# The last causal attention: two batches of a query tile computed together in halves of the TensorE array

**Trace summary.** The page is one execution under the profiler, slowest core; times in us unless marked ns, Lnnn a source line. Parts: engine busy times, 40 slices in busy tenths (PEclk is TensorE's granted clock), DMA queues, the critical chain, the costliest instruction groups (busy, mean ns, idle before and its releaser), DMA issues.

```text
span 653.0 us, 7117 instructions
## 1 busy us (share of the span) xinstructions
PE 404.0 (62%) x2268; PEld 234.0 (36%) x2269; DVE 447.1 (68%) x1094; ACT 266.5 (41%) x541; POOL 59.7 (9%) x32
## 2 busy tenths in 40 slices
PE   5894656567030426962256661995297699966997
PEld 3122444142020323331254551653132466764332
DVE  0987978979989658979755999995846365642000
ACT  2002135446540143541024663870653547552554
POOL 0000722010040000020000001550000000000000
PEclk9997555859565656966576997898788779985999
DMA  9900000000000000000000000000000000000001
GB/s 350 375 2 0 1 0 1 2 1 0 1 1 0 0 1 0 2 1 1 0 0 1 1 0 0 0 0 3 1 0 2 0 2 0 1 2 0 1 13 24
DMA packets 7342, 12.82 MB, mean 20 GB/s; under 512 B 4112, under 2 KB 4112, under 8 KB 6928
## 3 DMA queue, kind: packets, MB, share of 16 engines
q1 hardware_dynamic: 7312, 12.45, 5.1%
HBM read 11.84 MB, written 0.59 MB: 19 GB/s over the span
## 4 chain that ended last, share of the span: by engine, by line
PE 36%; DVE 27%; ACT 5%; issue 5%; DVEq 1%; POOL 0%; POOLq 0%; ACTq 0%
PE ps L1503 5%; PE ps L1776 5%; PE ps L1521 4%; DVE SA L1136 4%; DVE SA L1259 3%; PE ps L1890 3%; PE ps L1909 2%; DVE SA L1137 2%; PE ps L1481 2%; DVE SA L1139 2%; PE ps L1687 2%; PE ps L1899 1%; PE ps L1678 1%; DVE st L748 1%; PE ps L1839 1%
## 5 line engine op out<-in xcount | busy, mean ns | idle before, releaser
L475 ACT ACTIVATE G<-ps,weights_sb 128x384 f32<-128x384 f32 x96 | 50.2, 577 | 41.3 <-PE ps L1506 31.5
L1481 PE MATMUL ps<-weights_sb,X 128*128 128x128 f32 x63 | 15.2, 425 | 66.4 <-DVE X L768 66.4
L1503 PE MATMUL ps<-XF,weights_sb 64*128 64x384 f32 x192 | 47.6, 580 | 0.3 <-DVE st L1091 0.3
L1687 PE MATMUL ps<-weights_sb,SA 128*128 128x128 f32 x54 | 11.6, 370 | 56.3 <-DVE SA L1139 56.3
L443 ACT ACTIVATE T<-XC 128x384 f32<-128x384 f32 x27 | 13.9, 520 | 76.6 <-DVE XC L749 76.5
L1521 PE MATMUL ps<-G,weights_sb 128*64 128x384 f32 x192 | 41.7, 513 | 1.8 <-ACT G L475 1.8
L1776 PE MATMUL ps<-G 128*128 128x360 f32 x96 | 34.6, 503 | 12.8 <-POOL G L407 12.3
L1750 PE MATMUL ps<-parts,ring 128*128 128x72 bf16 (+1 forms) x288 | 28.2, 251 | 13.9 <-DVE G L1253 12.5
L1481 PEld LDWEIGHTS ps<-weights_sb,X 128*128 128x128 f32 x63 | 12.5, 224 | 67.9 <-issue 44.7
L1469 DVE TENSOR_TENSOR H<-ps,H 128x384 f32<-128x384 f32 x3 | 1.7, 558 | 51.2 <-PE ps L1528 51.2
L919 DVE TENSOR_TENSOR gam<-gam,digit_values 128x864 bf16<-128x864 bf16 (+1 forms) x30 | 31.5, 1096 | 0.0
(11 more groups left out here) (400 smaller groups left out, 992.7 us busy)
## 6 DMA issues: line engine op xcount, KB each, us to landing
gam<-gammaT SPq DMA_DIRECT2D x2, 2048.0 KB, 13.0
G<-edges SPq DMA_DIRECT2D x2, 1024.0 KB, 11.7
weights_sb<-weights SPq DMA_DIRECT2D x1, 1385.0 KB, 15.9
weights_sb<-weights SPq DMA_DIRECT2D x1, 955.5 KB, 13.2
weights_sb<-weights SPq DMA_DIRECT2D x1, 900.0 KB, 12.0
weights_sb<-weights SPq DMA_DIRECT2D x1, 867.0 KB, 12.2
out<-H SPq DMA_DIRECT2D x6, 96.0 KB, 1.8
XF<-xT SPq DMA_DIRECT2D x1, 512.0 KB, 4.1
```

Of the source, the lines that this page charges most:

```text
L475: nc.scalar.activation(held_hidden(n, b), hidden_bank(n, b), func, bias=bias[:, j:j + 1]).then_inc(g_ready[m], 1)
L1481: last = nc.tensor.transpose(ps[:, c, j * P:(j + 1) * P], blk(src, BC * c + j), ident)
L1503: last = MM(hidden_bank(n, b), w(w1, own[b])[:, j * P:(j + 1) * P], XF[own[b], at], start=True, stop=gate is None)
L1687: last = MM(ps[:, c, j * P:(j + 1) * P], x[:, at:at + P], m, start=i == 0, stop=i == len(pairs) - 1)
```

**Timings so far.**

| what | before |
| --- | --- |
| median of 3 runs | 657.17 us (656.01 to 657.37) |
| profiled execution's own time | 654.84 us |
| its span in the trace | 653.0 us |
| mean granted TensorE clock | 0.777 |
| TensorE matmul busy | 404.0 us (62%) |
| VectorE busy | 447.1 us (68%) |
| ScalarE busy | 266.5 us (41%) |

**Computes.**

```python
def _L3_attn_ref(x, Wq, bq, Wk, bk, Wv, bv):
    q = jnp.einsum('btc,dc->btd', x, Wq) + bq
    k = jnp.einsum('btc,dc->btd', x, Wk) + bk
    v = jnp.einsum('btc,dc->btd', x, Wv) + bv
    scores = jnp.einsum('btd,bsd->bts', q, k) * x.shape[-1] ** (-0.5)
    scores = jnp.where(causal, scores, -jnp.inf)
    return jnp.einsum('bts,bsd->btd', jax.nn.softmax(scores, axis=-1), v)
...
h = h + _L3_attn_ref(_layernorm(h), ...)
h = h + _L3_ffn_ref(_layernorm(h), ...)
```

**Modification.** Queries become one tensor. A query tile's scores for both batches come from two products of 64 rows each, in the two row halves of the array. The mask is added by a bf16 product with the identity. Values are now the loaded operand (64 columns) and the turned probabilities move (128 columns); the two batches go to the two column halves, and the result, channels first, is copied and turned once per tile. Rounds are by tile: from tile 4 on one set of score banks serves both batches, and the scores of tile i + 1 wait for both exponentials of tile i. The key bias moves from ScalarE to VectorE, the first scores are issued ahead of the value projection, and the table for the square root is loaded after the last exponential rather than before the first squares. The core of the diff:

```diff
-        query3 = (NF, Z[:, :, :, :].rearrange("p k b d -> p (k b d)"))
+        causal_b = sb("causal_b", [P, P], BF16)
+        rest3 = sb("rest3", [P, 2 * B])
...
+        LAST = KB - 1
+        def scores_of(i, b):
+            if i < 4:
+                return ps[:, 2 * b + i % 2, 0:(i + 1) * P]
+            return ps[:, 2 * b:2 * b + 2, :].rearrange("p a n -> p (a n)")[:, 0:min((i + 1) * P, 1024)]
+        def scores_rest(b):
+            return ps[:, 4, b * P:(b + 1) * P]
+        def probabilities(i, b):
+            return Gw[:, (2 * (i % 2) + b) * N:(2 * (i % 2) + b) * N + (i + 1) * P]
+        def turned_probabilities(i, b, j, m=1):
+            at = (b * KB + j) * P
+            return (PTw if i % 2 else PRw)[:, at:at + m * P]
+        def out3_channels(i):
+            return Gw[:, 4 * N + (i % 2) * P:4 * N + (i % 2 + 1) * P]
...
-            pool.wait_ge(mlp_out[3], NCH)
-            for b in range(B):
-                pool.wait_ge(zeros_ready, b + 1)
-                nc.gpsimd.memset(query3[b][own[1 - b], 0:N], 0.0).then_inc(zeros_ready, 1)
...
-            def squares(chunks=range(NCH)):
-                if chunks[0] == 0:
+            def squares(chunks=range(NCH), ahead=True):
+                if chunks[0] == 0 and ahead:
                     load_table(ACT.Sqrt)
...
-                act.wait_ge(qk3_ready, c + 1)
+                act.wait_ge(qk3_ready, 2 * c + 1)
+                nc.scalar.activation(NF[:, c * CH:(c + 1) * CH], ps[:, 3 + c, 0:CH], ACT.Identity, bias=w("bq3"), scale=1.0).then_inc(q3_used, 1)
+            def expo(i, b):
+                u = 2 * i + b
+                act.wait_ge(shift3_ready, u + 1)
+                if i >= 2:
+                    act.wait_ge(pt3_ready, TURN_CHUNKS[u - 3])
+                bias = den3[:, 1, u:u + 1]
+                to, width = probabilities(i, b), min((i + 1) * P, 1024)
+                first = nc.scalar.activation(to[:, 0:width], scores_of(i, b), ACT.Exp, bias=bias, scale=SCALE, accum_out=den3[:, 2, u:u + 1])
+                if i == LAST:
+                    first = nc.scalar.activation(to[:, width:], scores_rest(b), ACT.Exp, bias=bias, scale=SCALE, accum_out=rest3[:, B + b:B + b + 1])
+                first.then_inc(p3_ready, 1)
+            def copies(i, b):
+                if i >= 2:
+                    act.wait_ge(o3_ready, i - 1)
+                for n, j, m in turn_chunks(2 * i + b):
+                    act.wait_ge(pt3_ready, n + 1)
+                    nc.scalar.activation(turned_probabilities(i, b, j, m), ps[:, 5 + n % 2, 0:m * P], ACT.Copy).then_inc(pt3_copied, 1)
+            def attended_copy(i):
+                act.wait_ge(o3_ready, i + 1)
+                if i >= 2:
+                    act.wait_ge(o3_turned, i - 1)
+                nc.scalar.activation(out3_channels(i), ps[:, 7, 0:P], ACT.Copy).then_inc(o3_copied, 1)
+            for i in range(KB):
                 for b in range(B):
-                    nc.scalar.activation(query3[b][own[b], c * CH:(c + 1) * CH], ps[own[b], 3 + c, 0:CH], ACT.Identity,
-                                         bias=w("bq3", own[b]), scale=1.0).then_inc(qk3_used, 1)
-            for c in range(NCH):
-                act.wait_ge(qk3_ready, NCH + c + 1)
-                nc.scalar.activation(SA[:, 1, c * CH:(c + 1) * CH], ps[:, (3 + NCH + c) % 8, 0:CH], ACT.Identity,
-                                     bias=w("bk3"), scale=1.0).then_inc(qk3_used, 1)
-            def expo(u):
-                L = (u // 2 + 1) * P
-                act.wait_ge(shift3_ready, u + 1)
-                if u >= 2:
-                    act.wait_ge(pt3_ready, turned_chunks(u - 1))
-                nc.scalar.activation(PR[:, u % 2, 0:L], ps[:, 3 * (u % 2):3 * (u % 2) + 3, :].rearrange("p c n -> p (c n)")[:, 0:L],
-                                     ACT.Exp, bias=den3[:, 1, u:u + 1], scale=SCALE, accum_out=den3[:, 2, u:u + 1]).then_inc(p3_ready, 1)
-            def copies(u):
-                if u >= 2:
-                    act.wait_ge(o3_ready, u - 1)
-                for cc in range(turned_chunks(u), turned_chunks(u + 1)):
-                    act.wait_ge(pt3_ready, cc + 1)
-                    c = cc - turned_chunks(u)
-                    j, m = 4 * c, min(4, u // 2 + 1 - 4 * c)
-                    nc.scalar.activation(PT[:, u % 2, j:j + m, :], ps[:, 3 * (u % 2) + c, 0:m * P].rearrange("p (j n) -> p j n", n=P),
-                                         ACT.Copy).then_inc(pt3_copied, 1)
-            expo(0)
-            for u in range(Q):
-                copies(u)
-                if u + 1 < Q:
-                    expo(u + 1)
-                if u in (2 * BC + 1, 4 * BC + 1):
-                    squares([u // (2 * BC) - 1])
+                    expo(i, b)
+                if i == LAST:
+                    load_table(ACT.Sqrt)
+                if i:
+                    attended_copy(i - 1)
+                for b in range(B):
+                    copies(i, b)
+                if i in (4, 7):
+                    squares([(i - 4) // BC], ahead=False)
+            attended_copy(LAST)
...
-            dve.wait_ge(v3_ready, 1)
+            link(V.tensor_copy(causal_b[:, :], w("causal")))
             for c in range(NCH):
+                dve.wait_ge(qk3_ready, 2 * c + 2)
+                V.tensor_scalar(SA[:, 1, c * CH:(c + 1) * CH], ps[:, (6, 7, 3)[c], 0:CH], w("bk3"), None, ALU.add).then_inc(k3_used, 1)
+            def largest(i):
+                dve.wait_ge(s3_ready, i + 1)
+                if i == LAST:
+                    link(V.tensor_reduce(rest3[:, 0:B], ps[:, 4, 0:B * P].rearrange("p (b n) -> p b n", b=B), AX.X, ALU.max))
+                for b in range(B):
+                    u = 2 * i + b
+                    link(V.tensor_reduce(den3[:, 0, u:u + 1], scores_of(i, b), AX.X, ALU.max))
+                    if i == LAST:
+                        link(V.tensor_tensor(den3[:, 0, u:u + 1], den3[:, 0, u:u + 1], rest3[:, b:b + 1], ALU.max))
+                    V.tensor_scalar(den3[:, 1, u:u + 1], den3[:, 0, u:u + 1], -SCALE, None, ALU.mult).then_inc(shift3_ready, 1)
+            def attended(i):
+                q = slice(2 * i, 2 * i + 2)
+                dve.wait_ge(o3_turned, i + 1)
+                if i == LAST:
+                    link(V.tensor_tensor(den3[:, 2, q], den3[:, 2, q], rest3[:, B:2 * B], ALU.add))
+                link(V.reciprocal(den3[:, 3, q], den3[:, 2, q]))
+                for b in range(B):
+                    V.scalar_tensor_tensor(H[:, i, b, :], ps[:, 4, b * D:(b + 1) * D], den3[:, 3, 2 * i + b:2 * i + b + 1], H[:, i, b, :],
+                                           ALU.mult, ALU.add).then_inc(o3_used, 1)
+            def value_bias(c):
+                dve.wait_ge(v3_ready, c + 1)
                 V.tensor_tensor(VT[:, BC * c:BC * c + BC, :, :].rearrange("p k b d -> p (k b) d"),
-                                ps[:, 3 + c, 0:CH].rearrange("p (q d) -> p q d", d=D), row(w("bv3"), 6),
+                                ps[:, 4 + c, 0:CH].rearrange("p (q d) -> p q d", d=D), row(w("bv3"), 6),
                                 ALU.add).then_inc(v3_used, 1)
-            def largest(u):
-                i, base = u // 2, 3 * (u % 2)
-                L = (i + 1) * P
-                dve.wait_ge(s3_ready, u + 1)
-                all3 = ps[:, base:base + 3, :].rearrange("p c n -> p (c n)")
-                link(V.tensor_tensor(all3[:, L - P:L], all3[:, L - P:L], w("causal"), ALU.add))
-                link(V.tensor_reduce(den3[:, 0, u:u + 1], all3[:, 0:L], AX.X, ALU.max))
-                V.tensor_scalar(den3[:, 1, u:u + 1], den3[:, 0, u:u + 1], -SCALE, None, ALU.mult).then_inc(shift3_ready, 1)
-            def attended(u):
-                i, b = u // 2, u % 2
-                dve.wait_ge(o3_ready, u + 1)
-                link(V.reciprocal(den3[:, 3, u:u + 1], den3[:, 2, u:u + 1]))
-                V.scalar_tensor_tensor(H[:, i, b, :], ps[:, 6 + u % 2, 0:D], den3[:, 3, u:u + 1], H[:, i, b, :],
-                                       ALU.mult, ALU.add).then_inc(o3_used, 1)
             def after_attention(c):
-                units = 2 * BC
                 if c == 0:
                     largest(0)
-                for u in range(units * c + (c > 0), min(units * (c + 1) + 1, Q)):
-                    if u + 1 < Q:
-                        largest(u + 1)
-                    if u:
-                        attended(u - 1)
+                    for n in range(NCH):
+                        value_bias(n)
+                    largest(1)
+                for i in range(BC * c + 1, min(BC * (c + 1) + 1, KB)):
+                    attended(i - 1)
+                    if i < LAST:
+                        largest(i + 1)
                 if c == NCH - 1:
-                    attended(Q - 1)
-                dve.wait_ge(o3_used, units * (c + 1))
+                    attended(LAST)
+                dve.wait_ge(o3_used, 2 * BC * (c + 1))
...
-            pe.wait_ge(xf_ready, 8 * NCH)
```

(137 more changed lines are left out.)

**Predicted.** TensorE was taken to bound the last attention's second half, the chain through three engines its first tiles. Terms 4 + 5 + 2.5 + 1.3 - 2 - 4, stated as some 6.7 us gained, gave 650.5 us, range 645 to 657.

**Outcome.** The edit saved 1.7% of the run time.

The kernel now takes 645.23 us, median of 4 runs (644.07 to 646.96), against 656.65 us before in the same comparison (656.01 to 657.37): ratio 0.9828, 95% interval 0.9801 to 0.9855, some 11.4 us gained. The profiled execution took 644.07 us.

A forecast was written before the change was run, and what follows sets the result against it.

The forecast's parts named there:

- Small tiles lose 2 us to a longer round: Small tiles of the last attention: both maxima and exponentials come before the next scores, a longer round, 2 us lost.
- Five us by the second tile: Start of the last attention: first scores ahead of value projection and bias, both batches in one round, 5 us gained.
- Table loads, 2.5 us inside the attention: Inside the attention: the 1.28 us table load and its partner before it leave the path, about 2.5 us gained.
- A pair of score halves at the price of one product: Scores, last attention: two 64-row products in the array's halves cost as much as one full product.
- values at 0.30 to 0.35 us a key tile: Values, last attention: 0.30 to 0.35 us per key tile for both batches, where four instructions cost 0.43.
- Four us over the late tiles: Late tiles: a round of both batches falls from about 8.9 us to 7.9, about 4 us gained over them.
- Four us lost in the last tile: Last tile: two maxima, two exponentials, a table load and the added copy and turn in a row, 4 us lost.
- 1.3 us from the load after the statistics: After the attention's table loads: the later load of 1.28 us goes too, entered as 1.3 us gained.
- The strongest way to the other side: Late tiles: more waiting keeps TensorE's clock near 0.54, products up to twice as long, 663 us; slower given 0.10.

**Why the prediction was right, and where its sum was not.**

The forecast was 650.5 us, faster, within 645 to 657; the kernel takes 645.23, inside by 0.23 us, which is less than its four executions differ among themselves (644.07 to 646.96); that it lies inside is partly luck. The direction was right, and so were the table loads and the last tile. One term of the sum had the wrong sign, two were too large, and one had the right size with only part of its reason. (The terms add up to 6.8 us, not 6.7.)

**The main cause.** Of 10.7 us between the two traces, 7.5 come from the first four query tiles, before the large products begin: 5.2 by the end of tile 1's exponentials, 2.3 from there to tile 3. The table loads add some 2.3 and the late tiles 2.8, and the last tile gives 4.0 back. In the first tiles the kernel before sent one unit after the other through three engines, and TensorE idled. The change takes both batches in one round and has the scores of the first two tiles under way at once. With the second of these alone taken out of a form of the new kernel that projects the values first, the time went from 646.4 to 651.1 us: 1.9 us were lost by tile 1 in the wait itself, and 2.1 more by tile 3, where TensorE, idle before, ran at half clock.

- *Small tiles lose 2 us to a longer round, as the next scores wait for both batches' exponentials.* Wrong, and the largest miss: they gained 2.3. The forecast overlooked that TensorE worked at half clock there before (granted 0.50 from 526 to 532 us), which its own rows hinted at (0.54). In the new kernel the clock stays at 1.00. Filling TensorE's idle time in the old kernel with products that nobody reads kept the clock up and made that kernel faster, 653.3 us against 655.6; tiles 1 to 3 gained 1.6 us. The longer round isn't a loss either: with the clock at full in both, tiles 1 to 3 took 8.86 us in that kernel and 8.10 in the new one.
- *Five us by the second tile, from scores ahead of the values and both batches in a round.* The size was right, 5.2, but the order wasn't the reason, so the size is partly luck: with the values and their bias put first again, tile 1 ended only 0.3 us later. The head start of tile 0, 2 us, is lost while tile 1 waits for the same values. Two tiles under way, which the forecast didn't name, are worth 1.9 us. The other 3 us were not tried alone. Read from the traces of the old kernel and of the new one with values first and one tile under way, 1.9 of them are there before VectorE sees the first scores: the projections start behind the first chunk of X's turn and not behind the last, 0.6 us, and take 5.23 us instead of 5.65, and the value bias follows each chunk instead of coming in one piece behind them all, 0.9 us. The remaining 1.1 us go with both batches in a round, which the forecast did name. The mask's move is worth next to nothing there: 0.53 us of additions on the chain before, 0.46 us of products in its place.
- *Table loads, 2.5 us inside the attention.* Right: 2.3 us between tiles 3 and 4 with the loads alone moved in the old kernel, which then took 653.8 us against 655.6; 1.8 us of it were left at the end of tile 8.
- *A pair of score halves at the price of one product, values at 0.30 to 0.35 us a key tile.* Nearly right for scores: 1.92 us for a pair in tile 7, where one product took 1.77, and 12.6 us busy in all instead of 25.2, part of which ran at half clock. Values came to 0.27 us, 12.1 us instead of 22.9. With both batches' scores through one row half the kernel took 668.0 us, and with both batches' values in one column half 648.9. The Trainium skill ("TensorEngine Tiling (Array Packing)", "Performance Considerations") advises to swap the operands and use two column tiles where the right-hand operand has 64 columns, and its overview names up to twice the speed. The traces agree at full clock: a factor of 1.84 for the scores of tile 7 (1.92 us for both batches, 1.77 for one before), and 1.87 for its values between one half and two (3.68 and 1.97 us).
- *Four us over the late tiles.* Too much: 2.8. TensorE was what the late tiles waited for before, busy for 29.5 of the 30.1 us from the end of tile 4 to that of tile 8. After, it is busy for 23.1 of 27.3 us, 6.4 less; now it waits for exponentials and copies (busy 8.2 of 10 us from 550 on), so the rest of the saving stays off the path.
- *Four us lost in the last tile.* Right: 4.0. After the last scores come two maxima, two exponentials, a table load of 1.28 us, the copies, and values in part at half clock. The forecast had not counted the clock, so that the size fits so well is partly luck: in the form that projects the values first, where the clock stayed at half for longer, this part took 1.6 us more.
- *1.3 us from the load after the statistics.* Only 0.7: that load had run beside a reduction of VectorE, 0.56 us long, which the square root has to wait for anyway.

**The strongest way to the other side**, a lower clock through the late tiles and 663 us, didn't come about: the clock stood at 1.00 through the late tiles. The price was of the right kind: with the scores of both batches in one row half the clock was at half from 525 to about 558 us and the kernel took 668.0 us. But that wasn't for more waiting, as the forecast had it. What keeps the clock up in the new kernel and not in that one, whose TensorE was busier, stays open.

**What to carry to other kernels.**

A stage of short rounds through several engines is worth more attention than its share of busy time suggests: here idle TensorE time was paid a second time, in the clock of the products that followed (1.9 us of waiting became 3.9). Halves of the array side by side were worth 1.8 to 1.9 in the time of the products, but once the products are no longer the limit, only what stands on the chain of a round comes back (2.8 of 6.4 us of TensorE time in the late tiles). When a start is made earlier, look for the next thing that the second round waits for: a head start of 2 us was worth 0.3.

**What the runs showed that was not expected.**

- The granted clock was 0.50 in a stretch in which TensorE was busy 4.4 of 5 us, with the scores of both batches in one row half of the array. In the kernel after it stood at 1.00 with 3.9 of 5 us busy.
- Products added for nobody made a kernel faster: six of them, 653.28 us against 655.64.
- Swapping the loaded and the moving operand gained nothing by itself at full clock, 4.13 us against 3.98 for the values of tile 8, though half as many columns are loaded: twice as many columns move.
